# Adding the causal mask on VectorE instead of with a TensorE product, for two of four query tiles

## What was changed

The product of identity and mask goes from TensorE. VectorE adds the mask to the diagonal blocks in PSUM, waits for that to be written, and then reduces as before. Query tile 1 has two diagonal blocks of 128x128 a unit, query tile 0 four.

```diff
+            masked = [0]
+
             def maxima(n, units):
...
                     else:
-                        dve.tensor_reduce(rmax[:, i, v:v + m], mx[u % 3][:, 0:m * w].rearrange("p (h w) -> p h w", w=w),
-                                          AX.X, ALU.max).then_inc(max_sb, 1)
+                        heads = mx[u % 3][:, 0:m * w].rearrange("p (h w) -> p h w", w=w)
+                        diagonal = heads[:, :, i * P:(i + 1) * P]
+                        dve.tensor_tensor(diagonal, diagonal, negb.unsqueeze(1).broadcast_to([P, m, P]), ALU.add
+                                          ).then_inc(masked_sb, 1)
+                        masked[0] += 1
+                        dve.wait_ge(masked_sb, masked[0])
+                        dve.tensor_reduce(rmax[:, i, v:v + m], heads, AX.X, ALU.max).then_inc(max_sb, 1)
...
-                    if m > 1:
-                        diagonal = mx[u % 3][:, 0:m * w].rearrange("p (h w) -> p h w", w=w)[:, :, i * P:(i + 1) * P]
-                        mm = pe.matmul(diagonal, identb[:], negb.unsqueeze(1).broadcast_to([P, m, P]), start=False, stop=True,
-                                       skip_group_check=True)
                     mm.then_inc(max_done, 1)
```

More of the change, by code:

```diff
@@ L368, in attention_program @@
         xf_sb, xfT_sb, lg_sb, ones_sb, mask_sb = (sem(n) for n in ("xf_sb", "xfT_sb", "lg_sb", "ones_sb", "mask_sb"))
-        half_sb, xlo_sb = sem("half_sb"), sem("xlo_sb")
+        half_sb, xlo_sb, masked_sb = sem("half_sb"), sem("xlo_sb"), sem("masked_sb")
         bn_rs, ln_rs, fn_rs = sem("bn_rs"), sem("ln_rs"), sem("fn_rs")
```

## What the kernel has to compute

```python
q, k, v = (split_heads(t @ W.T) for W in (Wq, Wk, Wv))      # B, 16, 512, 16
scores = einsum('bhsd,bhtd->bhst', q, k) / sqrt(16)
scores = where(causal, scores, -inf)
attn = softmax(scores, axis=-1)
t = t + (attn @ v).reshape(B, S, D) @ Wo.T
```

## Baseline

| | |
|---|---|
| median of three runs | 1053.0 us (1049.01 to 1054.51) |
| profiled execution | 1048.02 us, span 1046.1 us |
| TensorE matmul busy | 827.5 us (79%) |
| VectorE busy | 567.3 us (54%) |
| ScalarE busy | 345.8 us (33%) |
| mask products, 96 | median 284 ns, on TensorE |
| reductions behind them, 96 | 63.7 us, on VectorE |
| mean granted TensorE clock | 0.828 of full speed |

### One profiled run, no edit

How to read it: one execution, slowest core, us unless ns; L and a number is a source line. 1 busy time by engine, 2 the same in 40 slices (tenths; PEclk the granted TensorE clock), 3 DMA queues, 4 the chain that set the end, 5 groups by cost and what they waited for, 6 DMA issues and landing times. The chain is left out here.

```text
span 1046.1 us, 14991 instructions
## 1 busy us (share of the span) xinstructions
PE 827.5 (79%) x4628; PEld 560.2 (54%) x4629; DVE 567.3 (54%) x1480; ACT 345.8 (33%) x725; POOL 295.7 (28%) x340
## 2 busy tenths in 40 slices
PE   6999149759699899798997998998626899999930
PEld 5887125545356466455564565554425676666620
DVE  1454617546367375483773754712269455555557
ACT  3222011035345255453552544545100333333300
POOL 1213400012012021120120211212106677777720
PEclk9999565758879798897997989778855899999975
DMA  4110064280820904607209046000050233333359
GB/s 135 41 40 20 1 76 45 36 89 1 94 31 21 122 2 73 72 21 97 28 27 118 1 74 72 21 3 21 1 180 0 81 101 100 100 100 100 99 184 339
DMA packets 48228, 72.36 MB, mean 69 GB/s; under 512 B 7728, under 2 KB 28720, under 8 KB 47920
## 3 DMA queue, kind: packets, MB, share of 16 engines
q1 hardware_dynamic: 36912, 48.61, 27.3%
q0 software_dynamic: 6912, 18.88, 5.8%
q10 hardware_dynamic: 4352, 4.20, 1.1%
HBM read 28.15 MB, written 17.83 MB: 44 GB/s over the span
## 5 line engine op out<-in xcount | busy, mean ns | idle before, releaser
L529 ACT ACTIVATE prob<-sc 128x512 f32<-128x512 f32 x320 | 183.9, 599 | 265.0 <-PE sc L863 260.1
L637 DVE CUSTOM_DVE_ANT_0 mx<-mx,causal_row 128x384 f32<-128x384 f32 (+1 forms) x256 | 155.7, 641 | 184.6 <-PE mx L840 184.3
L493 POOL TENSOR_SCALAR_AFFINE_SELECT prob<-prob 128x512 f32<-128x512 f32 x128 | 79.8, 638 | 458.9 <-ACT prob L529 458.9
L863 PE MATMUL sc<-qst,kst 50*128 50x384 f32 (+3 forms) x512 | 158.6, 403 | 60.8 <-DMA qst<-nm 44.0
L840 PE MATMUL mx<-kst,qst 48*128 48x256 f32 (+3 forms) x512 | 170.6, 423 | 20.8 <-DMA kst<-kh 13.7
L863 PEld LDWEIGHTS sc<-qst,kst 50*128 50x128 f32 x512 | 83.5, 209 | 123.0 <-DMA qst<-nm 45.7
L840 PEld LDWEIGHTS mx<-kst,qst 48*128 48x128 f32 x512 | 91.3, 213 | 37.7 <-DVE rmax L637 15.6
L875 PE MATMUL pv<-prob,val 128*32 128x512 f32 (+3 forms) x1024 | 100.1, 543 | 0.0
L1141 POOL DMA_INDIRECT xg<-xf_dram,idx x72 | 72.5, 1008 | 25.1 <-issue 21.1
L1379 PE MATMUL hp<-w,xgT 128*128 x288 | 79.6, 399 | 0.0
L1146 POOL DMA_INDIRECT y_dram<-y,goal x72 | 71.3, 990 | 29.4 <-issue 15.8
(11 more groups left out here) (187 smaller groups left out, 1338.4 us busy)
## 6 DMA issues: line engine op xcount, KB each, us to landing
qst<-qh SPq DMA_DIRECT2D x64, 128.0 KB, 6.2
kst<-kh SPq DMA_DIRECT2D x64, 128.0 KB, 8.0
at_rank<-y_dram SPq DMA_DIRECT2D x32, 256.0 KB, 8.6
xs<-xT_dram SPq DMA_DIRECT2D x8, 512.0 KB, 3.7
qst<-ql SPq DMA_DIRECT2D x32, 128.0 KB, 7.0
kst<-kl SPq DMA_DIRECT2D x32, 128.0 KB, 8.0
xf_dram<-yT SPq DMA_DIRECT2D x8, 512.0 KB, 2.9
w<-w_dram SPq DMA_DIRECT2D x2, 2048.0 KB, 10.2
```

Source lines behind the costliest of these rows:

```text
L493: pool.affine_select(out=blk, in_=blk, compare_op=ALU.is_ge, fill=0.0, base=0, pattern=[[0, GH], [1, P]], channel_multiplier=-1).then_inc( ...
L529: act.activation(dst, src, ACT.Exp, scale=HD ** -0.5).then_inc(exp_sb, 1)
L637: dve.tensor_tensor_reduce(mx[u % 3][:, 0:w], mx[u % 3][:, 0:w], causal_row[:, S - w:S], 1.0, NEG, ALU.add, ALU.max, rmax[:, i, v:v + 1]). ...
L863: mm = pe.matmul(bank[:, at:at + S - t * P], stacked(kst[p], v, SROWS, t * P, (t + 1) * P), stacked(qst[p], v, SROWS, t * P, S), start=Tru ...
```

## On the chip

The kernel now needs 1.4% more time.

The changed kernel takes 1066.64 us (median of 4 runs, 1061.46 to 1069.27), against 1051.7 us of the kernel before on the same chip (4 runs). The ratio is 1.0136, with a 95% interval of 1.0087 to 1.0184: 14.9 us slower.

A forecast was written before the change was run, and what follows sets the result against it. TensorE was taken as the attention stage's busiest engine, with VectorE gapless around the altered units. Terms summed as 5 + 7 x 1.3 = 14 us, less a few for catching up: 1062 us, between 1049 and 1073, chance of slower 0.63.

The forecast's parts named there:

- Around the altered units VectorE works without a gap: Maxima of the attention stage: VectorE has no idle time and hands the three banks back late; a score product waited 0.29 us.
- VectorE gains 54 us of work: Eight additions of 128x256 and four of 128x512 a batch, plus 0.05 us lost overlap each: 6.7 us a batch.
- TensorE sheds 24 us: 96 mask products leave TensorE, about 0.21 us each and 0.33 us for the 32 wider ones: 3 us a batch.
- the other side: Ring and later idle time absorb VectorE's lag, two thirds of TensorE's 24 us stay: 1040 us; chance of faster 0.12.
- In batch 0: Both groups of six units end on VectorE; each adds 3.4 us and hides a part, so about 5 us.
- The first group: Other seven batches: of 3.4 us some 2 fill gaps or wait in the ring; TensorE's saving becomes waiting, 0.5 to 1.5 us net.
- The second group: End of each of the other seven batches: the last maximum, and with it the store, comes about 0.5 us later.
- VectorE catching up: Taken off the sum of 14 us: VectorE catching up takes back a few us.

## Review

### Why the prediction was right, and which of its terms were not

The prediction was 1062 us, between 1049 and 1073, slower; measured were 1066.6 us. **The main cause of the loss is VectorE's occupied time around the six middle units of a batch**: with the mask moved to VectorE there alone, and the six last units left as they were, the kernel took 1066.0 us, the whole loss; with it moved at the last six alone 1053.5 us, against 1051.8 us before. With the mask left out on both engines it took 1040.3 us, with the additions 1066.6 us, and with each addition cut to one column, a third of the time on VectorE, 1050.2 us. In the trace, between the first scores of the first and of the last batch, the additions cost TensorE 9.8 us of waits and 11.2 us in which the same matmuls took longer, with 17.5 us more of its work at the lower granted clock. The prediction had the waits as its mechanism and left the clock out.

- *Around the altered units VectorE works without a gap.* Not before the change: among the six middle units of the batch whose scores begin at 356.6 us it was idle for 1.7 us. After the change it had no gap there, from 379.6 to 396.7 us.
- *VectorE gains 54 us of work, 6.7 us a batch.* Right: 49.6 us of additions in the trace, and 52 us from start to start.
- *TensorE sheds 24 us.* The distances were read rightly: at the higher clock the next product started 0.21 us after a narrow mask product and 0.32 us after a wide one, medians of 57 and 23. But no more than half of it was to be had: with neither product nor addition the kernel took 1040.3 us, 12 us under before. In its trace, between the first scores of the first and of the last batch, 16.3 us more of TensorE's work ran at the lower clock than before. So the other side, in which VectorE's lag is absorbed and two thirds of the 24 us stay, asked for more than there was; two thirds are also 16 us and give 1037 us, not the 1040 us put down.
- *In batch 0, which has no scores beside it, both groups of six end on VectorE, for about 5 us.* Too large. The negation of the maxima came 5.1 us later there (204.94 to 210.04 us), but the scores that wait for it only 2.7 us later (218.86 to 221.55 us). The delay was taken for the delay of the scores; part of it was hidden.
- *The first group, the six middle units, costs 0.5 to 1.5 us net in each other batch.* Too small. The change at these six units alone cost 14 us, or 1.8 us a batch over eight. The prediction counted the ring of three banks, and met the residuals only as neighbours in VectorE's queue; it missed that TensorE's transposes of the next batch need them, a wait of up to 1.3 us in each of five batches (6.4 us in all) that the kernel before did not have, and it missed the lower clock.
- *The second group, the six last units, delays the last maximum, and with it the store and the scores, by 0.5 us.* This step failed. With the change at these units alone the kernel took 1053.5 us, 1.7 us more than before and not distinguishable from it. In the batch whose scores begin at 424.3 us before and 432.0 us after, the store of the maxima was issued 1.5 us later behind the first of the stores of query and key parts in its queue, and the scores began 17.4 us after that first store both times.
- *VectorE catching up takes back a few us.* Nothing of that is seen in the middle, where VectorE ran without a gap. With the statistics of the finished batch moved two or three units on, the changed kernel took 1058.2 us.

The prediction's terms summed to 14 us, and 14.9 us were measured; the few us taken off for catching up left it 5 us low. That the sum came so near is in part luck: the middle units cost about twice their term, while batch 0 and the last units cost less than theirs.

The granted clock, 0.812 against 0.828 in the profiled executions, does not tell fast kernels from slow ones by itself: it was 0.815 in the fastest kernel, the one without mask. It is part of how the time is lost, though. From the kernel without mask to the changed one TensorE's instructions are the same 4532, and their busy time rose from 816.7 to 826.6 us. With product and addition both in place the kernel took 1073.8 us, 22 us more than before, although TensorE was idle no longer than in the kernel before (54.7 and 55.3 us between the first scores of the first and of the last batch); there 29.3 us more of its work ran at the lower clock. In the ten us from 30 to 40 us after a batch's first scores, just behind the six middle units, the mean granted clock of the second to sixth batch was 0.90 before and without mask, 0.73 in the changed kernel and 0.73 with the middle units changed alone. It was 0.71 with the statistics moved too, a faster kernel, so this stretch alone does not settle what the clock cost. What made it fall stays open.

### What to carry to other kernels

Work moved from the busiest engine to one at 54% is paid where it lands, not on average: look at the second engine's queue in that stretch, and at everything behind the new work in it on which the first engine waits, here a residual addition and the next banks. Test the places one by one; here half of the moved work cost all of the time and the other half nothing that could be measured, and there the wait for a store shrank in its place. Work that stays on the tight engine can be made cheaper by moving its neighbours: 8 of 15 us came back by moving statistics by two or three units. And add up TensorE's idle time before blaming waits: here about half of what the additions cost was no waiting at all, but the same matmuls taking longer.

### What the runs showed of the hardware

- An instruction of VectorE that the next one waits for held the engine longer. The residual addition at 385.67 us (128x512, 0.68 us) was followed by the next start 0.60 us later; the mask addition at 386.27 us, of the same width and with a wait on its semaphore behind it, by 0.72 us. The Trainium skill, "VectorE: DVE Perf Modes", section "The DRAIN you can't avoid", says of a chain of eight copies that "the semaphore costs nothing extra"; here the measurement differs, by 0.12 us each, and it decides. The same section names the semaphore as one of the remedies when an instruction reads what the one before it wrote, as here; a kernel without that wait was not tried, so whether it is the wait or the reading that holds the engine is not shown.
- Between the first scores of the first and of the last batch the same matmuls kept TensorE busy for 408.3 us without the additions and for 419.6 us with them; 160.4 and 177.9 us of it were at the lower clock.
- The end of a batch was constant: over batches 2 to 6 (the first is batch 0) in the eight traces, the time from the first store of the query and key parts to the scores behind it was between 17.3 and 17.6 us in 28 of 40 cases, and between 16.7 and 18.7 us in all.
